# Two expert layers: routing the tokens in two batches instead of one, with ranks taken in bf16

## The diff under test

The tokens of each expert layer are split into two batches, halves of the groups. Each batch has its own regions in the row buffer, its own table of tiles and its own zero rows; the number of tiles becomes 2 * (K * TB + 8), where TB is half of TILES. SyncE loads the first batch's tiles after waiting for that batch's scatters alone, and waits for the second batch's before its first tile. GpSimd scatters batch 0 and half a group more, then one further row tile after each of the first stores. VectorE still works out both tables before its first expert weights. In routing, the one-hot matrices, the triangle and the ones are bf16 (small whole numbers, sums in fp32), and the engines work two groups ahead instead of one: in `tensor`, ranks(g) comes before logits(g + 2).

```diff
+BATCHES = 2
+TB = TILES // BATCHES
-MAXT = 2 * TILES + EXPERTS
-REGION = TOK + P
+MAXT = 2 * TILES + BATCHES * EXPERTS
+REGION = TOK // BATCHES + P
...
-            ohb = sb("ohb", [P, 2, GT, EXPERTS], stack=w)
-            ones = sb("ones", [P, P], stack=w)
+            ohb = sb("ohb", [P, 2, GT, EXPERTS], BF16, stack=w)
+            ones = sb("ones", [P, P], BF16, stack=w)
+            tri16 = sb("tri16", [P, P], BF16, stack=w)
...
-            NT = K * TILES + EXPERTS
+            NTB = K * TB + EXPERTS
+            NT = BATCHES * NTB
...
+                def rows_there(b):
+
+                    sp.wait_ge(Z["tab_ready"], base["tab_ready"] + b + 1)
+                    for e in range(EXPERTS):
+                        end = sp.value_load(ends_i[0:1, b, e:e + 1], min_val=0,
+                                            max_val=BATCHES * EXPERTS * REGION - P)
+                        sp.dma_start(xs[bass.ds(end, P), :], zrows[:]).then_inc(Z["zeros_in"], 16)
+                    sp.wait_ge(Z["zeros_in"], base["zeros_in"] + 16 * EXPERTS * (b + 1))
+                    for p in range(2):
+                        sp.wait_ge(Z[f"scat{p}"], base[f"scat{p}"] + 16 * K * TB // 2 * (b + 1))
+
+                rows_there(0)
                 for j in range(NIN):
                     load(j, j)
-                with sp.Fori(0, NT // NIN - 1) as i:
+                with sp.Fori(0, NTB // NIN - 1) as i:
                     for q in range(NIN):
                         load(NIN * i + NIN + q, q)
+                rows_there(1)
+                with sp.Fori(0, NTB // NIN) as i:
+                    for q in range(NIN):
+                        load(NIN * i + NTB + q, q)
...
-                    nc.tensor.matmul(PS[:, B_RK[g % 2], 0:n], tri[:], o, start=True, stop=False, skip_group_check=True)
+                    nc.tensor.matmul(PS[:, B_RK[g % 2], 0:n], tri16[:], o, start=True, stop=False, skip_group_check=True)
...
                 logits(0)
+                logits(1)
                 for g in range(GROUPS):
-                    if g + 1 < GROUPS:
-                        logits(g + 1)
                     ranks(g)
+                    if g + 2 < GROUPS:
+                        logits(g + 2)
...
                 turned(0)
+                turned(1)
                 for g in range(GROUPS):
-                    if g + 1 < GROUPS:
-                        turned(g + 1)
                     if K == 2:
                         ratio(g)
+                    if g + 2 < GROUPS:
+                        turned(g + 2)
...
                 rows(0)
+                rows(1)
                 for g in range(GROUPS):
+                    if g % GB == 0:
+                        nc.vector.tensor_copy(before[:], region[:, g // GB, :])
                     choices(g)
-                    if g + 1 < GROUPS:
-                        rows(g + 1)
+                    if g + 2 < GROUPS:
+                        rows(g + 2)
                     if K == 2:
                         weights(g)
                     slots_of(g)
-
...
-                dve.wait_ge(Z["tab_ready"], base["tab_ready"] + 1)
+                    if g % GB == GB - 1:
+                        tables(g // GB)
+
+                dve.wait_ge(Z["tab_ready"], base["tab_ready"] + BATCHES)
...
-                for g in range(GROUPS):
-                    scatter(g)
+                turns = [(g, k, c) for g in range(GROUPS) for k in range(GT) for c in range(K)]
+                first = K * TB + 4 * K
+                for g, k, c in turns[:first]:
+                    scatter(g, k, c)
...
                 for j in range(NT):
                     store(j, j % NIN)
+                    for g, k, c in turns[first + j:first + j + 1]:
+                        scatter(g, k, c)
```

More of the change, by code:

```diff
@@ L123, in build @@
         b2b = sb("b2b", [P, EXPERTS, D])
-        region = sb("region", [P, EXPERTS])
+        region = sb("region", [P, BATCHES, EXPERTS])
         jrow = sb("jrow", [P, MAXT])
@@ L219, in build @@
             rows_i = sb("rows_i", [P, MAXT], U32, stack=w)
-            ends_i = sb("ends_i", [P, EXPERTS], U32, stack=w)
+            ends_i = sb("ends_i", [P, BATCHES, EXPERTS], U32, stack=w)
             xin = sb("xin", [P, NIN, XW], stack=w)
@@ L226, in build @@
             yb = sb("yb", [P, 4, 2, YT, D], stack=w)
-        xs = nc.dram_tensor("rows_by_expert", (EXPERTS * REGION, XW), F32).ap()
+        xs = nc.dram_tensor("rows_by_expert", (BATCHES * EXPERTS * REGION, XW), F32).ap()
         ys = {m: nc.dram_tensor(f"rows_by_token_{m}", (2 * TOK + P, D), F32).ap() for m in "UV"}
@@ L1418, in experts @@
             K = 2 if m == "U" else 1
-            NT = K * TILES + EXPERTS
+            NTB = K * TB + EXPERTS
+            NT = BATCHES * NTB
             GROUPS = TILES // GT
+            GB = GROUPS // BATCHES
             STEPS = NT + 2
@@ L1425, in experts @@
                          copy_ready=GROUPS, rank_done=GROUPS, idx_ready=GROUPS, gd_ready=GROUPS, ge_ready=GROUPS,
-                         tab_ready=1, t_done=NT, xt_ready=NT, wcur_ready=NT, up_done=NT, h_ready=NT,
+                         tab_ready=BATCHES, t_done=NT, xt_ready=NT, wcur_ready=NT, up_done=NT, h_ready=NT,
                          down_done=NT, y_ready=NT, yb_used=YC)
@@ L1433, in experts @@
             if m == "V":
-                U_K, U_NT = 2, 2 * TILES + EXPERTS
+                U_K, U_NT = 2, 2 * TILES + BATCHES * EXPERTS
                 base.update({n: U_NT if c == NT else c for n, c in sizes.items()})
                 base["gd_ready"] = base["ge_ready"] = 0
-                base["zeros_in"] = 16 * EXPERTS
+                base["zeros_in"] = 16 * BATCHES * EXPERTS
                 for p in range(2):
@@ L1472, in sync @@
                 sp.dma_start(b2b[:], src[f"ffn{k}_b2"].partition_broadcast(P)).then_inc(s(f"{m}_w_loaded"), 16)
[L1474 to L1480, removed]
                 def load(j, q):
-                    row = sp.value_load(rows_i[0:1, bass.ds(j, 1)], min_val=0, max_val=EXPERTS * REGION - P)
+                    row = sp.value_load(rows_i[0:1, bass.ds(j, 1)], min_val=0, max_val=BATCHES * EXPERTS * REGION - P)
                     if inner(j - NIN, 0, NT):
@@ L1641, in vector @@
                 nc.vector.memset(XN[:, :, :, :, D + 1:D + 2], 0.0)
-                nc.vector.tensor_copy(before[:], region[:])
+                nc.vector.tensor_copy(tri16[:], tri[:])
                 dve.drain()
@@ L1715, in slots_of, with tables @@
                     dve.drain()
+                def tables(b):
+                    own, of = region[:, b, :], slice(b * NTB, (b + 1) * NTB)
+                    nc.vector.tensor_tensor(cnt[:], before[:], own, ALU.subtract)
+                    nc.vector.tensor_copy(ends_i[:, b, :], before[:])
+                    dve.drain()
+                    e_t = tab[:, 0:EXPERTS * TB].rearrange("p (e t) -> p e t", t=TB)
+                    nc.vector.tensor_tensor(e_t, cnt[:].unsqueeze(2).to_broadcast([P, EXPERTS, TB]),
+                                            jrow[:, 0:TB].unsqueeze(1).to_broadcast([P, EXPERTS, TB]), ALU.is_gt)
+                    dve.drain()
+                    nc.vector.tensor_reduce(part[:, 0, :], e_t, AX_X, ALU.add)
+                    dve.drain()
+                    nc.vector.tensor_tensor_scan(part[:, 1, :], cones[:], part[:, 0, :], 0.0, ALU.mult, ALU.add)
+                    dve.drain()
+                    nc.vector.tensor_tensor(part[:, 2, :], part[:, 1, :], part[:, 0, :], ALU.subtract)
+                    dve.drain()
+                    nc.vector.tensor_scalar(part[:, 0, :], part[:, 1, :], float(P), None, ALU.mult)
+                    nc.vector.tensor_scalar(start[:], part[:, 2, :], float(P), None, ALU.mult)
+                    per_tile = lambda v: v.unsqueeze(1).to_broadcast([P, NTB, EXPERTS])
+                    t_e = tab[:, 0:NTB * EXPERTS].rearrange("p (j e) -> p j e", e=EXPERTS)
+                    some = EXPERTS - 1
+                    j_of = lambda n: jrow[:, 0:NTB].unsqueeze(2).to_broadcast([P, NTB, n])
+                    dve.drain()
+                    nc.vector.tensor_tensor(t_e[:, :, 0:some], j_of(some),
+                                            part[:, 0, 0:some].unsqueeze(1).to_broadcast([P, NTB, some]), ALU.is_ge)
+                    dve.drain()
+                    nc.vector.tensor_reduce(eid_f[:, 0:NTB], t_e[:, :, 0:some], AX_X, ALU.add)
+                    dve.drain()
+                    nc.vector.tensor_tensor(t_e, j_of(EXPERTS), per_tile(start[:]), ALU.subtract)
+                    dve.drain()
+                    nc.vector.tensor_tensor(t_e, t_e, per_tile(cnt[:]), ALU.min)
+                    dve.drain()
+                    nc.vector.tensor_tensor(t_e, t_e, per_tile(own), ALU.add)
+                    nc.vector.tensor_tensor(tab2[:, 0:NTB, :], per_tile(iota8[:]),
+                                            eid_f[:, 0:NTB].unsqueeze(2).to_broadcast([P, NTB, EXPERTS]), ALU.is_equal)
+                    dve.drain()
```

(23 more changed lines are left out.)

## The computation

```python
def _L0_ffn_ref(x, Wg, W1, b1, W2, b2):            # called U in the kernel
    xs = x.reshape(-1, x.shape[-1])                # 4096 x 128
    gate_logits = xs @ Wg                          # 8 experts
    weights, sel = jax.lax.top_k(gate_logits, 2)
    weights = jax.nn.softmax(weights, axis=1)
    h = jax.nn.relu(jnp.einsum('td,edf->etf', xs, W1) + b1[:, None, :])   # 512 wide
    out_e = jnp.einsum('etf,efd->etd', h, W2) + b2[:, None, :]
    picked = out_e[sel, tok[:, None]]
    return jnp.einsum('tk,tkd->td', weights, picked)

def _L1_ffn_ref(x, gate_W, gate_b, W1, b1, W2, b2):    # called V in the kernel
    top1 = jnp.argmax(x @ gate_W + gate_b, axis=-1)
    for e in range(8):
        mask = (top1 == e)[:, None]
        h = gelu((x * mask) @ W1[e] + b1[e])
        out = out + (h @ W2[e] + b2[e]) * mask

x = x + _L0_ffn_ref(_layernorm(x), ...)    # third layer
x = x + _L1_ffn_ref(_layernorm(x), ...)    # last layer
```

## Baseline

| | |
|---|---|
| median of 3 runs | 2072.04 us |
| the profiled execution's own time / its span | 2068.95 us / 2067.1 us |
| busy: PE, PEld, VectorE, ScalarE, GpSimd | 80%, 53%, 63%, 45%, 38% |
| mean granted TensorE clock | 0.891 of full speed |
| scatters of rows (L1824), both layers | 96, 979 ns each |
| tiles of U and V | 72 and 40 |
| chain that ended last | PE 58%, DVE 23%, issue 6%, GpSimd 5% |

### Its profile

One profiled execution on the slowest core, in us unless ns is written; L12 is line 12 of the kernel. 1 busy time (PEld: TensorE's weight loads), 2 busy tenths in 40 slices (PEclk: granted clock), 3 DMA queues, 4 the chain that ended last, 5 costly groups with the idle time before them and its releaser, 6 DMA issues.

```text
span 2067.1 us, 55056 instructions
## 1 busy us (share of the span) xinstructions
PE 1650.5 (80%) x20275; PEld 1085.5 (53%) x20276; DVE 1309.2 (63%) x2482; ACT 936.1 (45%) x2140; POOL 777.4 (38%) x525
## 2 busy tenths in 40 slices
PE   2999997758778878887752699489999979996495
PEld 1777774423323333432242688366666656665395
DVE  4666666748899999889843244545555556665333
ACT  1555554546667666666310355233343323331063
POOL 0111113526666676666537444211111022221543
PEclk9999998988899989988955799789999989997598
DMA  5000030000000000000001122400000300000123
GB/s 127 18 15 15 15 102 1 0 0 0 1 0 0 0 0 0 0 0 0 1 17 62 52 58 58 110 17 16 13 15 15 96 2 0 0 0 7 48 61 114
DMA packets 83304, 54.66 MB, mean 26 GB/s; under 512 B 14845, under 2 KB 76149, under 8 KB 83216
## 3 DMA queue, kind: packets, MB, share of 16 engines
q1 hardware_dynamic: 75520, 38.73, 7.0%
q0 software_dynamic: 6656, 12.70, 1.8%
q10 hardware_dynamic: 1040, 2.10, 0.4%
HBM read 37.64 MB, written 16.89 MB: 26 GB/s over the span
## 4 chain that ended last, share of the span: by engine, by line
PE 58%; DVE 23%; issue 6%; POOL 5%; DVEq 3%; ACT 2%; DMA 2%; POOLq 2%; SPq 1%; ACTq 0%
DVE hs L1338 11%; PE PS L484 7%; DVE PS L1332 6%; PE PS L1572 5%; PE PS L1561 5%; PE PS L521 4%; PE PS L489 3%; POOL rows_by_expert L1824 3%; PE PS L528 3%; PE PS L1148 3%; PE PS L511 2%; PE PS L442 2%; PE PS L538 2%; PE PS L385 2%; PE PS L462 2%
## 5 line engine op out<-in xcount | busy, mean ns | idle before, releaser
L821 POOL TENSOR_TENSOR qexp<-qT,mask 128x512 f32<-128x512 f32 (+1 forms) x96 | 127.3, 1326 | 734.7 <-DVE qT L626 459.2
L1397 POOL TENSOR_TENSOR hC<-hs,Cb 128x1024 f32<-128x1024 f32 x128 | 313.6, 2450 | 184.0 <-DVE hs L1338 148.7
L1338 DVE TENSOR_TENSOR_SCAN hs<-dA,PS 128x1024 f32<-128x1024 f32 x128 | 292.7, 2286 | 20.4 <-issue 20.1
L1148 PE MATMUL PS<-hC,ident 128*128 128x512 f32 x512 | 275.3, 665 | 12.9 <-POOL hC L1397 9.6
L638 DVE TENSOR_REDUCE negm<-PS 128x8 bf16<-128x1024 f32 (+1 forms) x160 | 195.0, 1219 | 57.8 <-PE PS L442 53.3
L783 ACT ACTIVATE pT<-PS 128x512 f32<-128x512 f32 x192 | 107.4, 595 | 162.9 <-PE PS L489 102.7
L1243 ACT ACTIVATE dA<-delta,Aneg 128x504 f32<-128x504 f32 x256 | 167.9, 705 | 21.7 <-DVE delta L1298 21.3
L1332 DVE TENSOR_TENSOR PS<-u,PS 128x1024 f32<-128x1024 f32 x128 | 157.1, 1228 | 28.0 <-PE PS L1160 11.8
L1148 PEld LDWEIGHTS PS<-hC,ident 128*128 128x128 f32 x512 | 104.6, 211 | 129.3 <-issue 101.2
L484 PE MATMUL PS<-qexp,kT 32*128 32x256 f32 x1024 | 145.2, 400 | 4.0 <-ACT pT L780 1.8
L1261 ACT ACTIVATE Cb<-PS 128x512 f32<-128x512 f32 x128 | 75.3, 589 | 136.9 <-POOL hC L1397 73.6
(11 more groups left out here) (283 smaller groups left out, 3356.1 us busy)
## 6 DMA issues: line engine op xcount, KB each, us to landing
ctxb<-in_ctx SPq DMA_DIRECT2D x64, 128.0 KB, 2.1
E_W<-in_ffn_W SPq DMA_DIRECT2D x32, 256.0 KB, 5.2
xin<-rows_by_expert SPq DMA_DIRECT2D x112, 65.0 KB
yb<-rows_by_token_U SPq DMA_DIRECT2D x16, 256.0 KB, 4.8
yb<-rows_by_token_V SPq DMA_DIRECT2D x8, 256.0 KB, 4.3
out<-X SPq DMA_DIRECT2D x8, 256.0 KB, 4.0
rows_by_expert<-XN,idx_g POOLq DMA_INDIRECT x96, 2.3
rows_by_token_U<-ysb,xin POOLq DMA_INDIRECT x72
```

The lines of the kernel that those rows point to most:

```text
L821: nc.gpsimd.tensor_tensor(qexp[:, p, 0:QN].rearrange("p (b h q) -> p b h q", b=BPT, h=HG), qT[:, p, :].rearrange("p (b q) -> p b q", b=BPT ...
L1148: last = nc.tensor.matmul(PS[:, B_Y[m], :], ident[:], hC[:, n % NX, m, :], start=n == 0, stop=n == DSTATE - 1)
L1338: nc.vector.tensor_tensor_scan(hs[:, n % NH, :, :].rearrange("p m n -> p (m n)"), dA[:, n % NA, :, :, :].rearrange("p m b q -> p (m b q)") ...
L1397: nc.gpsimd.tensor_tensor(hC[:, n % NX, :, :], hs[:, n % NH, :, :], Cb[:, n % 2, :].unsqueeze(1).to_broadcast([P, HALVES, CHUNK]), ALU.mul ...
```

## Expected

The prediction took U's loop to be bound by GpSimd's 64 scatters and V by routing itself. Its terms summed to -17 us in U and +1 us in V, together -16 us, or 2056 us, range 2036 to 2080 us.

## On the chip

The changed kernel takes 2048.73 us (median of 5 runs, 2048.15 to 2051.4) against 2072.04 us before: a ratio of 0.99, 95% interval 0.9886 to 0.9914, so 23 us less.

What follows compares the result with a forecast made beforehand.

Steps and rivals of the forecast that it cites:

- V's head start: V, before its tile loop: groups closer, first group sooner, shorter path to the first tile, less a second table; 24 us gained.
- U's loop starts earlier: U, before its tile loop: 32 scatters instead of 64 and a first scatter some 7 us sooner; 47 us gained.
- U: 8 more tiles: U's tile loop: eight added tiles at 2.13 us each; 17 us lost.
- U: scatters between stores: U's tile loop: GpSimd needs 0.5 us over TensorE's pace for 24 tiles, partly hidden by buffers; 8 us lost.
- U: pause between batches: U's tile loop: SyncE writes eight zero rows and waits, with 8 tiles loaded ahead; 5 us lost.
- V: 8 more tiles: V's tile loop: eight added tiles at 1.88 us each; 15 us lost.
- V: scatters between stores: V's tile loop: GpSimd needs 0.8 us over TensorE's pace for 12 tiles, partly hidden by buffers; 5 us lost.
- V: pause between batches: V's tile loop: SyncE writes eight zero rows and waits, with 8 tiles loaded ahead; 5 us lost.
- three intervals: V's routing: groups about 9 us apart instead of 14.7, so the three intervals between them give 17 us.
- the second table: V's routing, before the tile loop: making a second table of tiles costs 5 us.
- The third part: V, from the tables to the first tile: a shorter path, claimed to give a few us more.
- the halved scatters in U: U, before its tile loop: the loop needs 32 scatters instead of 64, at 1.26 us each; 40 us less.

## Review

### Why the prediction came close, and where it was off

**The main cause.** The kernel is 23 us faster because of the two routing edits, the rank products in bf16 and the engines working two groups ahead; the batches, the largest part of the diff, take part of that gain away. With the new routing and one batch the kernel took 2038.5 us, with both 2048.7 us; with the batches and the old routing it took 2093.0 us, 20 us over the 2073.0 us of the kernel before. So the batches cost 10 us on the new routing and 20 us on the old. On the new routing they bring 3.1 us in U and cost 13.1 us in V. The two costs differ in V's head start: the batches bring it 18.7 us on the new routing and 6.7 us on the old (last store of U to first of V, 638.1 to 619.4 and 657.5 to 650.8 us). The traces show the likely reason in what V's first load waits for. With the new routing and one batch GpSimd's 32 scatters run without gaps and end last: the last starts at 1929.2 us and the first load comes at 1932.3, and two batches take that wait away. In the kernel before, the scatters were done sooner (the last started at 1955.4 us) than the zero rows, issued from 1952.1 to 1960.5 us, after which the first load came at 1962.5.

The ledger from the traces, first store and last store of each loop, forecast against measured (us):

| term | forecast | measured | from |
|---|---|---|---|
| U's loop starts earlier | -47 | -48.3 | first store 1165.4 to 1117.1 |
| U: 8 more tiles | +17 | +17.0 | 8 x 2.13, the old pace |
| U: scatters between stores | +8 | +8.4 | 28th store 65.8 us after the first, 27 x 2.13 = 57.4 |
| U: pause between batches | +5 | +9.1 | the rest of a loop 34.5 us longer |
| V's loop starts earlier | -24 | -38.1 | last store of U to first of V, 657.5 to 619.4 |
| V: 8 more tiles | +15 | +15.0 | 8 x 1.88, the old pace |
| V: scatters between stores | +5 | +6.6 | 16th store 34.8 us after the first, 15 x 1.88 = 28.2 |
| V: pause between batches | +5 | +10.2 | the rest of a loop 31.8 us longer |
| sum | -16 | -20.1 | span -20.2, medians -23.3 |

The price of the eight tiles is taken at the old pace, and the pauses are what is left. With the pauses gone the loops grew by 25.1 and 21.6 us over the kernel before; the scatters between stores took 8.6 and 6.9 us of that there, which leaves 16.5 and 14.7 us for the eight tiles.

**What held.** That U's loop waits for GpSimd's scatters and needs half of them with two batches held to about a microsecond. The first scatter comes about 8 us sooner (7 was forecast): the ranks no longer stand behind the next group's transposes and logits, and their nine products take 0.5 us from the first to the last (1057.17 to 1057.65 us) instead of 4.0. In the kernel before the first of them stands at

```profile
1062.14 0.67 PE L1533 MATMUL PS<-ohb,tri 128*128 128x64 f32 x2
```

and the eight others run from 1062.60 to 1066.13 us. The price of the added tiles and of scatters between stores held too: a store and a scatter take 2.58 us together, TensorE's tile 2.13 us in U. So 24 such pairs lose 10.9 us against TensorE's pace, and the buffers give 2.5 us of that back in U when the scatters end.

**First step that failed: V's head start, 24 us forecast, 38.1 measured.** It has three parts. The first group came 8.4 us sooner. From the first group's rows to the end of the last table of tiles VectorE took 28.0 us instead of 45.1. The rows of each group (`idx_g`) and the ends of the tables (`part`) on VectorE, before:

```profile
1906.15 0.17 DVE L1714 CAST idx_g<-slot_f 128x8 uint32<-128x8 f32 x1 [0.45 <-issue]
1920.84 0.17 DVE L1714 CAST idx_g<-slot_f 128x8 uint32<-128x8 f32 x1
1935.52 0.17 DVE L1714 CAST idx_g<-slot_f 128x8 uint32<-128x8 f32 x1
1943.95 0.17 DVE L1714 CAST idx_g<-slot_f 128x8 uint32<-128x8 f32 x1
1951.25 0.08 DVE L1767 MEMSET part<- 128x24 f32 x1
```

and after:

```profile
1883.92 0.17 DVE L1729 CAST idx_g<-slot_f 128x8 uint32<-128x8 f32 x1
1890.22 0.18 DVE L1729 CAST idx_g<-slot_f 128x8 uint32<-128x8 f32 x1
1896.29 0.08 DVE L1776 MEMSET part<- 128x24 f32 x1
1901.02 0.17 DVE L1729 CAST idx_g<-slot_f 128x8 uint32<-128x8 f32 x1
1906.01 0.23 DVE L1729 CAST idx_g<-slot_f 128x8 uint32<-128x8 f32 x1
1911.92 0.08 DVE L1776 MEMSET part<- 128x24 f32 x1
```

Groups of V came 6.3, 4.7 (without the table between them) and 5.0 us apart, where the forecast had 9. It had also read three intervals of 14.7 us in the kernel before; they were 14.7, 14.7 and 8.4 us, the last short because no further group is prepared in it. The three intervals so became 21.8 us shorter instead of 17, and the second table added 4.7 us (5 forecast). With the bf16 operands alone groups came 11.2 us apart; with the lead of two groups as well little but VectorE's own work of a group was left between two groups. The third part, from the tables to the first store, had some 5 us in the forecast (24 is 17 + 7 + 5 - 5) and was the largest miss: SyncE's zero rows (8.4 us in the kernel before) and first load used to come after VectorE's one table and held the loop back, 22.6 us from the table's end to the first store. With two tables they run while VectorE makes the second, and the first store follows the second table's end after 10.1 us: 12.5 us gained. With one batch and the new routing the distance between U's last and V's first store shrank by 19.4 us, so about half of the 38.1 us is the batches' part.

**Second step that failed: the pause between the batches, 5 us forecast in each layer, 9.1 and 10.2 measured.** The forecast let eight loaded tiles cover most of it. They do not, because a load waits for the store of the tile eight before it, so at the seam the eight are partly used: in U TensorE transposed its last loaded tile at 1198.1 us, when SyncE had issued two of its eight writes, and then waited 8.1 us for the load. With the second batch's zero rows written right after the first eight loads instead, both loops were 9.4 and 10.1 us shorter and the kernel took 2028.8 us. With that pause gone two batches are ahead of one, 2028.8 against 2038.5 us. The two failed steps have opposite signs: V's head start was 14.1 us larger than forecast, and the pauses cost 9.3 us more. That the sum came within 8 us of the measured median is in part luck.

The Trainium skill, "DMA: Bandwidth & Descriptors", section "Anatomy of one DMA — SWDGE (gpsimd) path", gives for a transfer issued by GpSimd a nearly constant cost of about 2.0 us beside its bytes, most of it the receipt of the write. The trace agrees roughly: GpSimd's scatters of 128 rows land 2.4 us after their issue (median). Its section "Rules for kernel authors" says to issue a transfer early and to wait for it late. Moving the zero rows follows that rule, and here it was worth 20 us over both layers; of the 10.2 us from the first of the eight writes to the next load in U, 8.0 us were their issue and the rest their landing. That load, issued by SyncE at 1206.30 us, let TensorE go at 1208.26.

**What the forecast did not split.** It counted the halved scatters in U (40 us) as the change's main gain, next to a price of 30 us for that loop, and never put the question what the kernel would be with one batch. With one batch and the new routing it is 2038.5 us, so as they stood the batches were no gain. The routing of the kernel before makes the answer plainer still: with it and two batches V's loop starts 9.3 us sooner than before, and is 31.6 us longer.

### What to carry to other kernels

When a change has several parts, write the ledger of each by itself: here a small change of type and order carried the gain (34 us together, 20 us of them with bf16 operands alone) and the large restructuring cost 10 us. Splitting work into batches is paid in padding (8 more tiles in each layer, 32 us at the old pace) and in everything that is done once per batch; put the second batch's setup where its queue has slack, not at the seam. A lead of eight buffers is not eight steps of cover when the buffers are freed by the far end of the pipeline.

### What the runs showed of the hardware that was not expected

- The rank products shrank by far more than the type's width. Eight products of 64 columns took 3.53 us in fp32 (before) and 0.45 us in bf16, both at a granted clock of 0.50. In fp32 each product is two records, each with a weight load of its own, and the sixteen loads take 3.53 us; in bf16 the eight loads together take 0.38 us.
- Eight writes of zero rows on SyncE take 8.0 to 8.5 us to issue, about 1.1 us from one to the next ((8.00 - 0.33) / 7), though each record lasts 0.33 us.
- The pause also costs clock. The windows of the changed kernel around U's seam (us; busy time of PE, PEld, DVE, ACT and POOL with their instructions; granted clock, DMA share, GB/s):

```profile
1195.00:1203.00 8.00, 5.16 (x47) 4.97 (x45) 4.04 (x12) 3.54 (x14) 4.01 (x5) 1.00 0.28 80
1203.00:1213.00 10.00, 4.27 (x19) 3.98 (x20) 0.58 (x2) 1.31 (x5) 0.92 (x2) 0.55 0.19 48
1213.00:1220.00 7.00, 7.00 (x59) 7.00 (x59) 3.00 (x9) 4.42 (x18) 3.15 (x3) 0.91 0.07 15
```

  TensorE stood idle for 8.1 us and the granted clock fell from 1.00 (the 2.4 GHz level) to a mean of 0.55 over these 10 us, close to the 1.2 GHz level (0.50): the eight products of L1575 took 1.06 us before the pause and 1.91 us after it. The Trainium skill, "TensorE: Matmul & The Clock Gate", section "What's actually happening", says that the idle state is the throttled one and that activity releases it. These rows agree: once busy again, TensorE took 1.06 us for the same eight products at 1214.51 us. The second store behind the pause comes 3.5 us after the first, where the pace is 2.1 us, so 1.4 us more is lost there.
- Scatters and stores woven together did not slow each other: in the alternating stretch a store and a scatter took 1.30 and 1.27 us with their gaps, the scatter alone 1.26 us.
